# Third parts of the weighted one-hots made by GpSimd instead of VectorE, in an adaptive-layernorm block with product-key experts

**Trace summary.** The page is one execution under the profiler, slowest core; times in us unless marked ns, Lnnn a source line. Parts: engine busy times, 40 slices in busy tenths (PEclk is TensorE's granted clock), DMA queues, the critical chain, the costliest instruction groups (busy, mean ns, idle before and its releaser), DMA issues.

```text
span 1908.2 us, 50215 instructions
## 1 busy us (share of the span) xinstructions
PE 1475.8 (77%) x22048; PEld 983.5 (52%) x22048; DVE 1501.9 (79%) x3595; ACT 625.2 (33%) x938; POOL 136.7 (7%) x137
## 2 busy tenths in 40 slices
PE   5675288887877978878788884787879787878776
PEld 4443155555545645545454462465647464655546
DVE  4884488778697788868889606889898989889896
ACT  2002133333543444444454541313131313223230
POOL 1000111111011110110110110000000000000000
PEclk8777567675977687778888766788989898989898
DMA  8369543221232022202122040000000000000000
GB/s 199 75 154 160 121 92 72 65 60 17 66 65 58 11 65 58 61 15 57 33 36 57 25 108 16 1 2 6 2 7 2 7 2 6 7 1 7 1 6 7
DMA packets 131422, 86.15 MB, mean 45 GB/s; under 512 B 100738, under 2 KB 118276, under 8 KB 126724
## 3 DMA queue, kind: packets, MB, share of 16 engines
q1 hardware_dynamic: 131204, 82.95, 19.9%
HBM read 31.54 MB, written 49.28 MB: 42 GB/s over the span
## 4 chain that ended last, share of the span: by engine, by line
DVE 44%; PE 40%; ACT 7%; issue 6%; DMA 1%; POOL 1%; SPq 1%; DVEq 0%; POOLq 0%; ACTq 0%
DVE mraw L1281 10%; DVE tb L1324 7%; DVE zb L1329 7%; PE pb L1049 5%; PE pb L962 3%; PE pb L1074 3%; PE pb L1063 3%; PE pb L941 3%; DVE iv L1383 3%; DVE sv L1376 2%; PE pb L974 2%; ACT et L638 2%; PE pb L904 2%; DVE r L1459 2%; PE pb L887 2%
## 5 line engine op out<-in xcount | busy, mean ns | idle before, releaser
L1281 DVE TENSOR_REDUCE mraw<-pb 128x2 f32<-128x1024 f32 (+3 forms) x304 | 351.5, 1163 | 117.2 <-PE pb L892 83.0
L638 ACT ACTIVATE et<-pb 128x1024 f32<-128x1024 f32 x224 | 229.1, 1023 | 150.9 <-PE pb L904 149.7
L1324 DVE TENSOR_TENSOR tb<-cst,zb 128x31 f32<-128x31 f32 (+15 forms) x496 | 192.5, 388 | 56.4 <-POOL cst L555 43.6
L1329 DVE TENSOR_TENSOR zb<-zb,tb 128x31 f32<-128x31 f32 (+15 forms) x496 | 179.3, 361 | 13.7
L887 PE MATMUL pb<-kall,qa 64*128 64x512 bf16 (+3 forms) x768 | 140.2, 404 | 56.6 <-DVE mraw L1281 55.1
L1063 PE MATMUL pb<-r,hoty 128*128 128x64 bf16 x3072 | 126.8, 209 | 68.9 <-DVE r L1459 56.9
L941 PE MATMUL pb<-et,a_all 128*9 128x128 f32 x3584 | 174.4, 323 | 1.2 <-ACT rts L651 0.5
L904 PE MATMUL pb<-qm,kall 64*128 64x128 bf16 x2304 | 136.0, 249 | 38.8 <-ACT ed L638 17.0
L1063 PEld LDWEIGHTS pb<-r,hoty 128*128 128x128 bf16 x3072 | 120.7, 109 | 80.3 <-DVE r L1459 59.1
L1049 PE MATMUL pb<-h2T,down_s 128*128 128x512 f32 x256 | 133.3, 675 | 33.6 <-ACT su L722 33.6
L904 PEld LDWEIGHTS pb<-qm,kall 64*128 64x128 bf16 x2304 | 81.4, 106 | 101.6 <-ACT et L638 35.1
(11 more groups left out here) (193 smaller groups left out, 2226.4 us busy)
## 6 DMA issues: line engine op xcount, KB each, us to landing
ed_d<-ed SPq DMA_DIRECT2D x32, 1024.0 KB, 4.5
cst<-ed_d SPq DMA_DIRECT2D x128, 64.0 KB, 4.9
qs_d<-qkp SPq DMA_DIRECT2D x48, 128.0 KB, 2.4
ks_d<-qkp SPq DMA_DIRECT2D x48, 128.0 KB, 2.4
qa<-qs_d SPq DMA_DIRECT2D x64, 96.0 KB, 2.6
kall<-ks_d SPq DMA_DIRECT2D x8, 672.0 KB, 22.8
xin<-L_attn_hidden_states SPq DMA_DIRECT2D x4, 512.0 KB, 9.4
kall<-onesk SPq DMA_DIRECT2D x2, 1024.0 KB, 18.9
```

The costliest lines, as they stand in the source:

```text
L638: nc.scalar.activation(dst, src, ACT.Exp, scale=SCALE).then_inc(s["exp_done"], 1)
L1281: V.reduce_max(mraw[:, bb, :, g0:g0 + count, c0 // 512], unit_bank(k)[:, :].rearrange("p (e n) -> p e n", e=2)[:, :, 0:count * w].rearrang ...
L1324: V.tensor_tensor(tb[:, 0:u, 0:w], xb[:, par, j:j + 1, u:].broadcast_to([P, u, w]), zb[:, par, 0:u, j:j + 1].broadcast_to([P, u, w]), ALU. ...
L1329: V.tensor_tensor(zb[:, par, 0:u, u:], zb[:, par, 0:u, u:], tb[:, 0:u, 0:w], ALU.add).then_inc(s["dve"], 1)
```

**Old kernel.**

| engine | busy us | share of the span |
|---|---|---|
| PE (matmul) | 1475.8 | 77% |
| DVE | 1501.9 | 79% |
| ACT | 625.2 | 33% |
| POOL | 136.7 | 7% |

**Computes.**

```python
q = (hidden_states @ Wq.T).reshape(b, t, 2, HEADS, RDIM // 2)
sim = jnp.einsum('pbthn,hkpn->pbthk', jnp.transpose(q, (2, 0, 1, 3, 4)), keys)
sx, ix = jax.lax.top_k(sim[0], TOPK)
sy, iy = jax.lax.top_k(sim[1], TOPK)
all_scores = (sx[..., :, None] + sy[..., None, :]).reshape(b, t, HEADS, TOPK * TOPK)
all_indices = (ix[..., :, None] * NUM_KEYS + iy[..., None, :]).reshape(b, t, HEADS, TOPK * TOPK)
scores, pk = jax.lax.top_k(all_scores, TOPK)
indices = jnp.take_along_axis(all_indices, pk, axis=-1)
down, up = down_embed[indices], up_embed[indices]
w = jnp.einsum('btd,bthkd->bthk', hidden_states, down)
w = jax.nn.silu(w) * jax.nn.softmax(scores, axis=-1)
experts_states = jnp.einsum('bthk,bthkd->btd', w, up)
mlp = jax.nn.silu(hidden_states @ Wg.T) * (hidden_states @ Wu.T) @ Wd.T
return mlp + experts_states
```

**Patch.** The third of the three products of a round is made by POOL, which waits for `hotx` of that round (a new semaphore) and for its buffer of `r`. TensorE's `spread`, and whatever writes over `hotx` or the index tiles, waits for both engines' products. VectorE has one step less in each round, so behind the last quarter only the second product is left.

```diff
+            def last_parts(m):
+                mine = slice(m % B * NT, (m % B + 1) * NT)
+                g.wait_ge(s["hot_x"], m + 1)
+                if m >= 2:
+                    g.wait_ge(s["w_ps"], QT * (m - 1))
+                nc.gpsimd.tensor_tensor(r4[:, 2, m % 2, :, :, :], hotx[:, :, :, :],
+                                        w4[:, 2, mine, :].unsqueeze(2).broadcast_to([P, NT, NCH, P // NT]), ALU.mult).then_inc(s["r_rest"], 1)
+            for m in range(B * NI):
+                last_parts(m)
...
             def spread(i, t):
                 n = B * i + t
-                pe.wait_ge(s["r_ready"], 3 * (n + 1))
+                pe.wait_ge(s["r_ready"], 2 * (n + 1))
+                pe.wait_ge(s["r_rest"], n + 1)
                 pe.wait_ge(s["hot_y"], n + 1)
...
                 if i:
-                    v.wait_ge(s["r_ready"], 3 * B * i)
+                    v.wait_ge(s["r_ready"], 2 * B * i)
+                    v.wait_ge(s["r_rest"], B * i)
                     v.wait_ge(s["hot_y"], B * i)
...
                 if m:
-                    v.wait_ge(s["r_ready"], 3 * m)
+                    v.wait_ge(s["r_ready"], 2 * m)
+                    v.wait_ge(s["r_rest"], m)
                 if m >= 2:
                     v.wait_ge(s["w_ps"], QT * (m - 1))
-                lk(V.tensor_tensor(hotx[:, :, :, :], ix4[:, mine, :].unsqueeze(2).broadcast_to(shape),
-                                   iotac[:, :, :].unsqueeze(1).broadcast_to(shape), ALU.is_equal))
+                V.tensor_tensor(hotx[:, :, :, :], ix4[:, mine, :].unsqueeze(2).broadcast_to(shape),
+                                iotac[:, :, :].unsqueeze(1).broadcast_to(shape), ALU.is_equal).then_inc(s["hot_x"], 1)
+                v.wait_ge(s["hot_x"], m + 1)
                 yield
...
-                for part in range(3):
+                for part in range(2):
                     V.tensor_tensor(r4[:, part, m % 2, :, :, :], hotx[:, :, :, :], w4[:, part, mine, :].unsqueeze(2).broadcast_to(shape), ALU.mult).then_inc(s["r_ready"], 1)
                     yield
```

More of the change, by code:

```diff
@@ L117, in adaln_block @@
             "mlp_ps", "q_ps", "q_sb", "sim_ps", "sim_red", "sub_ready", "ex_ready", "ivf_ready", "ivr_ready",
-            "hot_y", "r_ready", "w_ps", "g_ready", "su_ps", "su_sb", "acc_ps", "out_ready", "out_st",
+            "hot_y", "r_ready", "r_rest", "hot_x", "w_ps", "g_ready", "su_ps", "su_sb", "acc_ps", "out_ready", "out_st",
             "dve", "passed_dve", "passed_pe", "passed_pool")
```

**Predicted.** The prediction took the chain of waits between VectorE and TensorE in the expert half as the bound. Losing about 7 us a block over eight blocks, 50 to 55 us, gave 1908 + 52 = 1960 us, range 1926 to 1996.

**Effect.** The kernel now needs 1.8% more time.

The changed kernel takes 1940.9 us (median of 4 runs, 1931.83 to 1948.35) against 1908.43 us: a ratio of 1.0183, 95% interval 1.0137 to 1.0229. The profiled execution took 1945.36 us with a span of 1943.6 us. The attention half is untouched (the first index tile of the expert half is written at 1221.6 us, before at 1223.9). From block to block of the expert half the kernel before needs 88.8 us and the changed one 93.0 us (means of six), and the last block grows from 57.5 to 66.9 us.

A forecast was written before the change was run, and what follows sets the result against it.

The forecast's parts named there:

- a late result: Rival in the follow-up experiments: POOL is merely slow, so its product reaches TensorE late; no chance was given.
- That a product on VectorE is partly on the path: Expert half: 32 products of 1.22 us leave VectorE, 39 us, of which perhaps 10 lie on the path.
- That VectorE is held up for the whole POOL instruction: Expert half: VectorE, reading two SBUF operands, waits until POOL's product ends; 4.0 us lost, 2.8 net in each later round.
- That `hoty` is what stands in the first round: First round of a block: hoty waits for POOL with nothing between, 3.5 us net, less 1.3 to spare, 2.2.
- POOL's duration: POOL's product of 2048 elements: about 4.7 us, estimated by elements from 2.35 us for 1024.
- The prediction's sum for a round: Net loss in each round of an expert block: 2.2, 2.8, 2.4 and nothing, about 7 us a block.
- The last block: Last of eight expert blocks: said to have less around it, within a total of 50 to 55 us.

**Why the prediction was right.**

The forecast was slower, 1960 us with a range of 1926 to 1996; 1940.9 us was measured. The direction and the main mechanism were right. One duration in the sum was too large, the first round went in another order than was said, and the last block was put too low.

**The main cause.** While POOL's product runs, VectorE's instructions with two SBUF operands stand until it has ended. The making of the one-hot `hoty` takes 5.22 us instead of 2.29 in three rounds of four, and in the first round VectorE's two products take 5.79 us together where three took 3.49. With the third product made by no engine the kernel took 1894.43 us (0.995 of the kernel before on the same chip), and with a POOL product that nobody waits for on top of that 1953.7 us (1.0241). So POOL's reading beside VectorE costs it all, and a late result nothing. With a POOL instruction of 3.51 us that only writes, at the same moments, the kernel took 1896.31 us (0.9951) and `hoty` 2.28 us.

**That a product on VectorE is partly on the path: right.** It was put at perhaps 10 of 39 us. The kernel without the third product gained 9.6 us. The change therefore has a saving of about 10 us in it, and the held-up VectorE costs about 45 us (1.0183 / 0.995 - 1, of 1908 us, is 45; 1940.9 - 1894.4 is 46).

**That VectorE is held up for the whole POOL instruction: right.** It was read off one pair of rows in the attention half: a product of 60 elements on VectorE took 0.64 us instead of 0.22 beside POOL. The memory page of the Trainium skill, "SBUF — State Buffer", section "Who interferes with whom", says the same as a rule: an instruction of VectorE with two SBUF inputs contends with a GpSimd instruction that reads SBUF, not with one that only writes it. It calls the ports that the two engines share an exclusive lock, and says that the order of issue decides which of them blocks. The runs agree with each part: `hoty` stands behind a reading product (5.22 us) and not behind a memset (2.28 us); the weighing, with one operand in PSUM, runs beside POOL in its usual 0.69 us; and in the first round, where `hoty` starts 0.04 us earlier, it is POOL that waits, 5.74 us instead of 3.64.

**That `hoty` is what stands in the first round: wrong, at no cost to the sum.** There `hoty` keeps its 2.29 us, POOL waits for it, and then VectorE's first product waits for POOL. The loss is the same in size, since POOL's whole product still lies between VectorE's instructions: 5.79 - 3.49 = 2.3 us, where POOL's 3.64 us less the product saved give 2.4.

**POOL's duration: the term that was too large.** 4.7 us was estimated by elements from an fp32 product of 1024 elements (2.35 us); the bf16 product of 2048 took 3.64 us. The prediction named this doubt, and gave about 1925 us for a POOL product of 3 us. The "GPSIMD Engine Reference" of the Trainium skill, section 3.1, has 4497 ns for an add of 2048 fp32 elements; no run here has that form, and the bf16 product is 0.9 us below it.

The prediction's sum for a round was POOL's duration, less the weighing of 0.65 us that POOL's start lies beside (in rounds 2 and 3), less the saved product of 1.2 us, less what VectorE had to spare (1.3 us in round 1, 0.34 in round 3). With 3.64 us in place of 4.7 it comes near the block that was measured. The measured side is the start of TensorE's `spread` (its matmuls over `r`) in each round, round 1 counted from the writing of the index tile that opens the block and the others from one `spread` to the next, after against before:

| round | forecast us | the same sum with 3.64 us | measured us, by that round alone |
|---|---|---|---|
| 1 | 2.2 | 3.64 - 1.2 - 1.3 = 1.1 | 12.74 - 11.57 = 1.2 |
| 2 | 2.8 | 3.64 - 0.65 - 1.2 = 1.8 | 13.92 - 12.37 = 1.6 |
| 3 | 2.4 | 3.64 - 0.65 - 1.2 - 0.34 = 1.45 | 17.89 - 16.56 = 1.3 |
| 4 | 0 | 0 | 12.97 - 12.98 = 0.0 |

(The index tile is written at 1504.91 us after and 1495.57 before; the first of 48 matmuls starts at 1517.65, 1531.57, 1549.46 and 1562.43 us after, at 1507.14, 1519.51, 1536.07 and 1549.05 us before.) The sum with 3.64 us is 4.4 us a block and the measured rounds make 4.1; the mean of six blocks is 4.2. The forecast was 7.

**The last block: mis-sized the other way.** It was said to lose less, with less work around it. In fact TensorE starts its `spread` there right behind VectorE's last product in every round, so nothing is to spare and every round counts in full: counted from the opening of the block, the starts of `spread` fall back by 2.3, 4.1, 5.9 and 7.7 us, 2.3 and three times 1.8. The block lost 9.3 us, the largest loss of all. The last 1.6 us of it go with TensorE's clock. The last two stretches begin with these rows, before and after:

```profile
1893.86 1.57 PE L1063 MATMUL pb<-r,hoty 128*128 128x64 bf16 x48 [2.81 <-DVE r L1459]
...
1927.66 2.32 PE L1074 MATMUL pb<-r,hoty 128*128 128x64 bf16 x48 [4.64 <-DVE r L1473]
```

From there to the end the mean granted clock was 0.94 of full speed before and 0.84 after, so more of the time went by at the lower of the two levels (1.2 instead of 2.4 GHz), after a wait of 4.64 us instead of 2.81, and 160 matmuls took 11.87 us instead of 10.28. This clock share was seen in the two traces and not tested by a run.

The 35.4 us between the two profiled spans are then: first block 3.0, six blocks 25.3, last block 9.3, less 2.3 us by which the changed kernel came to the expert half earlier in these two executions. With 3.64 us the sum, at 4.4 us for each of eight blocks, comes to 1943 us. That this is so near the 1940.9 measured is partly luck: it is too high for the six blocks and too low for the last.

**What to carry to other kernels.**

Before work goes from VectorE to GpSimd, look at what VectorE does at that moment. If it reads two operands from SBUF and GpSimd reads SBUF too, the engines take turns, as here, where 1.2 us saved cost 2.9. A mean that grows in a group of instructions nobody changed (`hoty`, 2286 to 4492 ns) is the sign of it in a profile, and one pair of contended and free rows of the kernel before was enough to forecast the direction here. The work that held nothing up in these runs was work that reads nothing (a memset), and POOL's product for as long as it lay beside an instruction of VectorE with an operand in PSUM (the weighing).

**What the runs showed of the hardware.**

- A POOL product of 2048 bf16 elements takes 3.64 us, or 4.05 us with other tiles and another repeated operand, one of 1024 bf16 elements 1.91 us, where fp32 took 2.35 us for 1024. What of the form makes the difference of 3.64 and 4.05 us was not tried.
- The engine that starts first is the one that does not wait, even where it is first by 0.04 us; both orders occur in every block. VectorE loses 3.4 us where POOL has to wait first (5.79 us for two products that take 2.35 us otherwise), and 2.9 us where POOL is first, since 0.56 us of its product then lie beside a weighing.
- A hold-up is written into the duration of the instruction, not into the idle time before it: `hoty` has 0.3 us of idle time in all, as before, and VectorE looks busier (79% to 80%) though it does less.
- A copy on POOL, which reads one operand, holds VectorE too. In the attention half of the kernel before, beside three copies in a row, VectorE's product of 87 elements took 0.96 us; with POOL idle it took 0.24:

```profile
216.22 3.25 POOL L562 COPY ed<-cst 32x1024 f32<-32x1024 f32 x3 [0.17 <-POOL a_all L572]
216.42 0.96 DVE L1324 TENSOR_TENSOR tb<-cst,zb 128x87 f32<-128x87 f32 x1
...
630.66 0.24 DVE L1324 TENSOR_TENSOR tb<-cst,zb 128x87 f32<-128x87 f32 x1
```
